# One block-diagonal product for the relative scores of two heads, placed behind the turned blocks

## The edit

The table `rel` of E's differences (48 rows of 254 columns, stored twice for the two partition halves) becomes a block-diagonal one of 128 rows and 2 x 254 columns, cleared first. One matmul over all 128 partitions then gives the relative products of an even and an odd head for one block of queries, where two matmuls over 48 partitions gave those of one head for two blocks. The step stands at the end of the list of a window instead of its start, with the same lead number, on TensorE and on ScalarE; the order of indices g, the buffer's second axis and the waits follow from that. The row form in HBM, its 382 columns and the number of transfers of each kind stay. Below, the renaming of the literal 4 to the constant RELS is left out.

```diff
@@ -457,16 +458,17 @@
     def put(*what):
         found[what] = len(found)
 
-    windows(([(LEAD_REL, 1, lambda g: put("r", g))] if A else [])
-            + [(0, 1, lambda g: put("s", g, 0)), (0, 1, lambda g: put("s", g, 1)),
-               (0, 1, lambda g: put("s", g, 2)), (0, 1, lambda g: put("s", g, 3)),
-               (LEAD_TURN, WIN, lambda g: put("t", g // WIN))])
+    windows([(0, 1, lambda g: put("s", g, 0)), (0, 1, lambda g: put("s", g, 1)),
+             (0, 1, lambda g: put("s", g, 2)), (0, 1, lambda g: put("s", g, 3))]
+            + ([(LEAD_REL, 1, lambda g: put("r", g))] if A else [])
+            + [(LEAD_TURN, WIN, lambda g: put("t", g // WIN))])
     return found
 
 
 def relative_parts(nc, emb, rel, identF):
 
-    s, give_back = semaphores(nc, "e_in e_turned e_copied e_diff e_high e_low e_placed")
+
+    s, give_back = semaphores(nc, "e_in e_cleared e_turned e_copied e_diff e_high e_low e_placed")
     with ExitStack() as ctx:
         raw = ctx.enter_context(nc.sbuf_tensor("e_raw", [P, 2, HD], F32))
         eT = ctx.enter_context(nc.sbuf_tensor("e_T", [HD, 2 * P], F32))
@@ -478,11 +480,12 @@
             def _(sp):
                 sp.dma_start(raw[:, 0, :], emb[0:P, :]).then_inc(s["e_in"], 16)
                 sp.dma_start(raw[0:NREL - P, 1, :], emb[P:NREL, :]).then_inc(s["e_in"], 16)
+                sp.wait_ge(s["e_cleared"], 1)
                 sp.wait_ge(s["e_low"], 1)
                 for p in range(2):
                     for at, part in enumerate((0, 1, 0)):
                         row = 64 * p + at * HD
-                        sp.dma_start(rel[row:row + HD, :].bitcast(F32),
+                        sp.dma_start(rel[row:row + HD, p, :].bitcast(F32),
                                      parts[:, part, :].bitcast(F32)).then_inc(s["e_placed"], 16)
                 sp.wait_ge(s["e_placed"], 16 * 6)
 
@@ -495,6 +498,7 @@
 
             @block.vector
             def _(dve):
+                nc.vector.memset(rel[:, :, :].bitcast(F32), 0.0).then_inc(s["e_cleared"], 1)
                 dve.wait_ge(s["e_turned"], 1)
                 nc.vector.tensor_copy(eT[:, 0:NREL], pt[0:HD, :, :].rearrange("p a b -> p (a b)")[:, 0:NREL]).then_inc(s["e_copied"], 1)
                 dve.wait_ge(s["e_copied"], 1)
...
@@ -545,8 +549,8 @@
         mT = sb("mT", [2 * HG * 4, P], F32R)
         if A:
             mpart = sb("mpart", [P, 2, HG * 4, 3])
-            rel = sb("rel", [P, NREL2], F32R)
-            relsb = sb("relsb", [P, 4, 2, REL])
+            rel = sb("rel", [P, 2, NREL2], F32R)
+            relsb = sb("relsb", [P, RELS, 2, REL])
             bias = sb("bias", [P, BIASES, 2, 3 * P])
             near = sb("near", [P, BANDS, HG, 4, 3 * P])
             relative_parts(nc, emb, rel, identF)
@@ -571,10 +575,10 @@
         def of_relative(g):
 
             u, j = divmod(g, WIN)
-            return u, 2 * (j // 4) + 1 - j % 2, 2 * ((j % 4) // 2)
+            return u, 2 * (j // 4), j % 4
 
         def relative_of(u, h, qb):
-            return WIN * u + 4 * (h // 2) + 2 * (qb // 2) + 1 - h % 2
+            return WIN * u + 4 * (h // 2) + qb
 
         def reduced(u, h, qb):
 
@@ -619,13 +623,12 @@
                 def store_relative(g):
                     sp.wait_ge(s["tail_ready"], g + 1)
                     sp.dma_start(RR[(g // WIN) % 2, 2 * (g % WIN):2 * (g % WIN) + 2, :, P + 1:P + 1 + REL]
-                                 .rearrange("q p c -> p q c"), relsb[:, g % 4, :, :]).then_inc(s["rel_out"][g % 4], 16)
+                                 .rearrange("q p c -> p q c"), relsb[:, g % RELS, :, :]).then_inc(s["rel_out"][g % RELS], 16)
 
                 def load_relative(g):
-                    sp.wait_ge(s["rel_out"][g % 4], 16 * (g // 4 + 1))
+                    sp.wait_ge(s["rel_out"][g % RELS], 16 * (g // RELS + 1))
                     if g >= BIASES:
-                        u, h, qb = of_relative(g - BIASES)
-                        sp.wait_ge(s["max_free"], reduced(u, h, qb + 1))
+                        sp.wait_ge(s["max_free"], reduced(*of_relative(g - BIASES)))
                     base = RR[(g // WIN) % 2, 2 * (g % WIN):2 * (g % WIN) + 2, :, :]
                     src = bass.AP(tensor=base.tensor, offset=base.offset + P - 1,
                                   ap=[[RELROW - 1, P], [P * RELROW, 2], [1, 3 * P]])
@@ -754,15 +757,12 @@
 
                 def relative(g):
                     u, h, qb = of_relative(g)
-                    row = 64 * (h % 2)
                     if g % WIN == 0:
                         pe.wait_ge(s["qs_in"][u % BODY], 96 * (u // BODY + 1))
                     wait(pe, s["pe_free"], at_ring["r", g] - RING + 1)
-                    for k in range(2):
-                        last = nc.tensor.matmul(pE[:, at_ring["r", g] % RING, k * NREL2:(k + 1) * NREL2],
-                                                qs[row:row + K2, u % BODY, h // 2, (qb + k) * P:(qb + k + 1) * P],
-                                                rel[row:row + K2, :], start=True, stop=True)
-                    last.then_inc(s["pe_full"], 1)
+                    nc.tensor.matmul(pE[:, at_ring["r", g] % RING, 0:2 * NREL2],
+                                     qs[:, u % BODY, h // 2, qb * P:(qb + 1) * P],
+                                     rel[:, :, :].rearrange("p k c -> p (k c)"), start=True, stop=True).then_inc(s["pe_full"], 1)
 
                 def weigh(g):
                     u, w, (_, jj, _) = place(g)
@@ -785,12 +785,11 @@
                                      ms[:, :, :].rearrange("p s r -> p (s r)").bitcast(F32),
                                      identF[:, :], start=True, stop=True).then_inc(s["pe_full"], 1)
 
-                windows(([(LEAD_REL, 1, relative)] if A else [])
-                        + [(0, 1, scores(0)), (LEAD_MAX, 1, maximum(1, 0)), (0, 1, scores(1)), (LEAD_MAX, 1, maximum(1, 1))]
+                windows([(0, 1, scores(0)), (LEAD_MAX, 1, maximum(1, 0)), (0, 1, scores(1)), (LEAD_MAX, 1, maximum(1, 1))]
                         + ([(0, 1, near_scores(0)), (0, 1, near_scores(1))] if A else [])
                         + ([(-1, 1, weigh)] if A else [])
                         + [(0, 1, scores(2)), (LEAD_MAX, 1, maximum(0, 0)), (0, 1, scores(3)), (LEAD_MAX, 1, maximum(0, 1))]
-                        + ([(0, 1, near_scores(2)), (0, 1, near_scores(3))] if A else [(-1, 1, weigh)])
+                        + ([(0, 1, near_scores(2)), (0, 1, near_scores(3)), (LEAD_REL, 1, relative)] if A else [(-1, 1, weigh)])
                         + [(LEAD_TURN, WIN, turn_max)])
 
             @block.vector
@@ -821,7 +820,7 @@
                         nc.vector.reduce_max(mpart[:, u % 2, at, 1:2], second[:, 0:far], AX.X)
                         dve.wait_ge(s["bias_in"][r % BIASES], 16 * (r // BIASES + 1))
                         nc.vector.tensor_tensor_reduce(out=near[:, u % BANDS, h, qb, lo:lo + len(blocks) * P],
-                                                       in0=second[:, far:HALF], in1=bias[:, r % BIASES, qb % 2, lo:lo + len(blocks) * P],
+                                                       in0=second[:, far:HALF], in1=bias[:, r % BIASES, h % 2, lo:lo + len(blocks) * P],
                                                        scale=1.0, scalar=-3.0e38, op0=ALU.add, op1=ALU.max,
                                                        accum_out=mpart[:, u % 2, at, 2:3]).then_inc(s["max_free"], 1)
                     if w % 4 == 3:
...
@@ -908,10 +907,10 @@
                     wait(act, s["od_out"][u % 2], 16 * (u // 2))
                     nc.scalar.copy(osb[:, u % 2, :], pO[:, :]).then_inc(s["ot_copied"], 1)
 
-                windows(([(LEAD_REL, 1, copy_relative)] if A else [])
-                        + [(0, 1, exp(0))] + ([] if A else [(-WIN - 1, WIN, copy_out)]) + [(0, 1, exp(1))]
+                windows([(0, 1, exp(0))] + ([] if A else [(-WIN - 1, WIN, copy_out)]) + [(0, 1, exp(1))]
                         + ([(-WIN, WIN, copy_out)] if A else [])
-                        + [(0, 1, exp(2)), (0, 1, exp(3)), (LEAD_TURN, WIN, copy_max)])
+                        + [(0, 1, exp(2)), (0, 1, exp(3))] + ([(LEAD_REL, 1, copy_relative)] if A else [])
+                        + [(LEAD_TURN, WIN, copy_max)])
     give_back()
 
 
```

More of the change, by code:

```diff
@@ L41 @@
 VW = 2 * HD
-REL = NREL - 1 + P
 RELROW = 512
@@ L433 @@
 K2M = KZ + 2
-NREL2 = NREL - 1
 HEADS = (0, 2, 1, 3)
@@ L439 @@
 BANDS = 3
+NREL2 = NREL - 1
 BIASES = 8
+RELS = 4
+REL = NREL2 + P
 SUMS = 2 * 2 * HG * HALF // P
@@ L521, in attend @@
     if A:
-        names, rings = names + " far_max tail_ready band_ready", dict(rings, rel_out=4, bias_in=BIASES)
+        names, rings = names + " far_max tail_ready band_ready", dict(rings, rel_out=RELS, bias_in=BIASES)
     s, give_back = semaphores(nc, names, **rings)
@@ L855, in tail @@
                     pool.wait_ge(s["pe_free"], at_ring["r", g] + 1)
-                    nc.gpsimd.tensor_copy(relsb[:, g % 4, :, NREL2:REL],
```

(9 more changed lines are left out.)

## The computation

```python
scores = einsum('bhqd,bhkd->bhqk', q, k)
pos = arange(T)
dist = clip(pos[None, :] - pos[:, None], -127, 127) + 127
R = E[dist]                                   # E is 255 x 16
bias = einsum('bhqd,kqd->bhqk', q, R)
attn = softmax(scores + bias, axis=-1)
out = einsum('bhqk,bhkd->bhqd', attn, v)
```

## Where the time went without the edit

| what | value |
| --- | --- |
| median of 3 runs | 4873.29 us |
| the profiled execution, its own time | 4861.18 us |
| its span | 4859.4 us |
| TensorE (PE) busy in the span | 4305.6 us, 89% |
| VectorE (DVE) busy | 3387.3 us, 70% |
| ScalarE (ACT) busy | 2869.8 us, 59% |
| first and last relative product | 262.2 and 2061.0 us |
| 400 to 700 us: PE, DVE, ACT busy of 300 | 299.19, 238.98, 228.35 us |

### One profiled run, no edit

The page is one execution under the profiler, slowest core; times in us unless marked ns, Lnnn a source line. Parts: engine busy times, 40 slices in busy tenths (PEclk is TensorE's granted clock), DMA queues, the critical chain, the costliest instruction groups (busy, mean ns, idle before and its releaser), DMA issues. The chain is left out here.

```text
span 4859.4 us, 78132 instructions
## 1 busy us (share of the span) xinstructions
PE 4305.6 (89%) x26090; PEld 2297.0 (47%) x26090; DVE 3387.3 (70%) x7327; ACT 2869.8 (59%) x5516; POOL 1409.4 (29%) x1694
## 2 busy tenths in 40 slices
PE   7679999999999999968797859999999999965991
PEld 4345555555555555547464533333333333345661
DVE  5467777777777778737123869999999999935223
ACT  2247777777777777746111216888888888854110
POOL 3334444444444444416102850000000000016005
PEclk9769999999999999988898978999999999987996
DMA  6678888888888888835453751222222222132555
GB/s 213 207 238 259 264 271 251 264 258 272 264 262 265 258 259 262 261 102 196 155 176 118 284 179 53 68 63 64 68 65 62 65 68 68 49 114 103 184 177 155
DMA packets 589436, 846.02 MB, mean 174 GB/s; under 512 B 67895, under 2 KB 467247, under 8 KB 589080
## 3 DMA queue, kind: packets, MB, share of 16 engines
q1 hardware_dynamic: 576792, 808.74, 54.6%
q0 software_dynamic: 12288, 32.80, 2.2%
HBM read 466.57 MB, written 375.41 MB: 173 GB/s over the span
## 5 line engine op out<-in xcount | busy, mean ns | idle before, releaser
L888 ACT ACTIVATE Aa_probs<-Aa_pE 128x512 f32<-128x512 f32 x2048 | 1120.6, 605 | 445.8 <-PE Aa_pE L714 400.1
L813 DVE TENSOR_REDUCE Ba_nm<-Ba_pM 128x1 f32<-128x1024 f32 x1024 | 1204.4, 1218 | 133.6 <-PE Ba_pM L737 133.6
L888 ACT ACTIVATE Ba_probs<-Ba_pE 128x512 f32<-128x512 f32 x2048 | 1065.8, 605 | 238.0 <-PE Ba_pE L691 230.3
L816 DVE TENSOR_REDUCE Aa_mpart<-Aa_pM 128x1 f32<-128x512 f32 x1024 | 704.3, 688 | 385.3 <-PE Aa_pM L749 374.3
L737 PE MATMUL Ba_pM<-Ba_ks,Ba_qs 62*128 62x512 f32 x2048 | 818.7, 473 | 47.8 <-DMA Ba_ks<-kb_parts 44.0
L749 PE MATMUL Aa_pM<-Aa_ks,Aa_qs 62*128 62x512 f32 (+3 forms) x2688 | 839.9, 397 | 5.8 <-DMA Aa_ks<-ka_parts 2.2
L691 PE MATMUL Ba_pE<-Ba_qs,Ba_ks 64*128 64x512 f32 x2048 | 746.8, 446 | 52.9 <-ACT Ba_probs L888 23.2
L699 PE MATMUL Aa_pE<-Aa_qs,Aa_ks 64*128 64x512 f32 (+3 forms) x2048 | 648.4, 376 | 4.6 <-DMA Aa_qs<-maxima 3.0
L691 PEld LDWEIGHTS Ba_pE<-Ba_qs,Ba_ks 64*128 64x128 f32 x2048 | 338.0, 185 | 637.4 <-ACT Ba_probs L888 553.9
L699 PEld LDWEIGHTS Aa_pE<-Aa_qs,Aa_ks 64*128 64x128 f32 x2048 | 336.3, 184 | 509.9 <-ACT Aa_probs L888 491.5
L775 PE MATMUL Aa_pO<-Aa_probs,Aa_vals 128*32 128x512 f32 x4096 | 546.4, 605 | 9.5 <-ACT Aa_probs L888 6.9
(11 more groups left out here) (247 smaller groups left out, 4792.5 us busy)
## 6 DMA issues: line engine op xcount, KB each, us to landing
Aa_bias<-relative_rows SPq DMA_DIRECT2D x512, 384.0 KB, 5.6
relative_rows<-Aa_relsb SPq DMA_DIRECT2D x512, 382.0 KB, 5.5
Aa_qs<-q_parts SPq DMA_DIRECT2D x384, 64.0 KB, 3.8
Aa_ks<-ka_parts SPq DMA_DIRECT2D x192, 128.0 KB, 5.8
Ba_qs<-q_parts SPq DMA_DIRECT2D x384, 64.0 KB, 2.3
Ba_ks<-kb_parts SPq DMA_DIRECT2D x192, 128.0 KB, 4.5
q_parts<-Ap_parts SPq DMA_DIRECT2D x32, 512.0 KB, 2.8
attended<-Aa_osb SPq DMA_DIRECT2D x64, 256.0 KB, 6.2
```

Source lines behind the costliest of these rows:

```text
L813: nc.vector.reduce_max(nm[:, u % 2, at:at + 1], both, AX.X, negate=True).then_inc(s["max_free"], 1)
L816: nc.vector.reduce_max(mpart[:, u % 2, at, 0:1], first, AX.X).then_inc(s["max_free"], 1)
L888: nc.scalar.activation(probs[:, g % 2, HEADS[n], :], pE[:, at_ring["s", g, n] % RING, :], ACT.Exp).then_inc(s["pe_free"], 1)
```

## On the chip

Change in run time: +0.37%.

| | before | after |
| --- | --- | --- |
| median, us | 4872.6 | 4892.95 |
| runs | 8, 4860.97 to 4882.34 | 8, 4879.59 to 4900.55 |
| span of the profiled execution, us | 4859.4 | 4894.3 |
| TensorE (PE) busy, us | 4305.6 | 4338.0 |
| instructions | 78132 | 77111 |

The kernel became slower: ratio 1.0037, 95% interval 1.0025 to 1.0049, which is some 18 us, between 12 and 24; the two medians of the table are 20.4 us apart. It has 512 products and 512 weight loads fewer and TensorE is busy for longer.

A forecast was written before the change was run, and what follows sets the result against it. TensorE was taken to bound attention A. Gains of 16 us in 320 windows with transposes and 6 us in the other 192, together about 22 us, gave 4851 us, between 4805 and 4890; faster by over 0.2% had chance 0.6.

The forecast's parts named there:

- I put the new cost at 0.20 us in the 320 windows with transposes.: Attention A, windows with transposes: relative products cost 0.20 us instead of 0.25, which gives 16 us.
- the bare stream of 508 columns: New product on TensorE: at 0.43 ns a column, 508 columns take 0.22 us, so the stream alone saves little.
- the load that goes away: TensorE, relative products: one weight load and one start are saved; 512 weight loads go in 512 windows.
- The gain in the other 192, held by ScalarE, at 0.03 us.: Attention A, windows without transposes: ScalarE busy 2.57 of 2.75 us, so little can be won; gain of 6 us.
- The order of the ring, the DMA count and the bytes stay.: Outside the products: ring order, DMA count and bytes were claimed unchanged; no time was put on them.
- The strongest way to the other side: Wide product in 320 windows costs 0.33 us instead of 0.25: 26 us more, 4899 us; slower was given 0.2.
- the drain: TensorE must drain both partition halves before and after the wide product, exposing 0.11 us of start: 0.08 us more a window.

## Afterwards

### Why the prediction was wrong

**The main cause of the outcome.** The kernel became some 18 us slower, and 13.6 us of that lie inside attention A, a stage of 512 windows, one for a block of 128 keys each, 320 with transposed blocks and 192 without. By the lengths of the windows the loss has two parts of about the same size. First, the product over 128 partitions ran beside nothing: with the wide product alone, at its old place, the stage took 12.8 us more, of which 6.4 were one stall of VectorE that the changed kernel's trace does not have, so 6.4 us are the product's. Run over 48 partitions instead of 128, with the same 508 columns, three windows in sixteen without transposes fell from 2.80 us back to 2.73. Second, the later place of the step shifts GpSimd's short copy that fills the tail of the relative rows: with the place alone, and the narrow products, the stage took 6.5 us more. With that copy cut to one column, the window in sixteen in which the row maxima are transposed fell from 4.51 and 4.59 us back to 4.36 and the stage by 5.8 us; the same cut in the kernel before left this window at 4.36.

Whole times support the sum and not the shares: they give the wide product alone a ratio of 1.0033 (10 to 22 us) and the place alone 1.0008 (-1 to 9 us), and they hold stalls and stretches outside the stage that vary between executions. The other 4 us of the 18 were not found; the interval of 12 to 24 us has room for none and for more.

**"I put the new cost at 0.20 us in the 320 windows with transposes."** This is the step that failed: the forecast took 0.05 us a window off the cost of the relative products, 16 us in all. It put the new cost even below the 0.22 us that it had worked out for the bare stream of 508 columns. The old pair of products cost 0.25 us there, by starts, for the same 508 columns, so at most 0.03 us a window was open to win, an estimate of 10 us from these rows. The new product costs the same 0.25: transposes to wide product 0.63 us, wide product to the next 0.41, the scores to the next transposes 0.67, together 1.71, less 0.80 and 0.66 for the same stretch without relative products. TensorE's weight loads around it:

```profile
1011.98 0.19 PEld L763 LDWEIGHTS Aa_pE<-Aa_rel,Aa_qs 128*128 128x128 f32 x1
1012.42 0.18 PEld L702 LDWEIGHTS Aa_pE<-Aa_qs,Aa_ks 64*128 64x128 f32 x1 [0.24 <-issue]
```

Its load starts during the last of the transposes, which also use all partitions, and it starts 0.17 us earlier behind them than a narrow product did; but the loads for the two halves start only 0.41 us behind the product's start, for 0.22 us of stream. I subtracted the load that goes away and not the change of shape from whole array to halves, which comes behind the wide product now and came behind the transposes before. The 16 us expected came out as none, and two windows in sixteen, of 3.91 us, lost 0.03 to 0.04; with the place alone they lost 0.04 to 0.05, so this loss has no single cause.

**"The gain in the other 192, held by ScalarE, at 0.03 us."** The sign was wrong: 6 us expected as a gain came out as 6 us of loss. ScalarE's busy share is no bound on a loss, and it did not even show that ScalarE held these windows. In the kernel before it stood in one of them for TensorE's scores:

```profile
1027.56 1.08 ACT L888 ACTIVATE Aa_probs<-Aa_pE 128x512 f32<-128x512 f32 x2 [0.20 <-PE Aa_pE L699]
```

The window in sixteen in which ScalarE is never idle stayed at 2.89 us. Before, a narrow product in one half started together with a product of scores in the other. The wide product takes 0.43 us from start to start with nothing beside it, and three windows in sixteen went from 2.73 and 2.74 us to 2.80 and 2.81: 0.2 us in sixteen, 6 us in the stage.

**"The order of the ring, the DMA count and the bytes stay."** True of the banks, and I stopped there. Seen around the loop the step kept its neighbours on TensorE, but its index came one window later, and GpSimd's list, which the diff does not edit, has the tail copy of that index ahead of its pass over the stored scores. So a copy of 0.40 us entered in front of the pass just when VectorE converts and subtracts the maxima. The next maximum started 0.84 or 0.92 us into the window and not 0.68, and the window's length followed: 4.36 us became 4.51 and 4.59, 32 times, which is 6 us.

**The strongest way to the other side** was the drain, that TensorE must finish both halves before and after the wide product, priced at 26 us in the windows with transposes. That TensorE loses its overlap of the two halves is right, and the place was not: there the new product cost the same 0.25 us as the old pair, not 0.33, and the loss came in the windows without transposes. That its time, 4899 us, was near the measured 4892.95 is luck: half of the loss in the stage came from another cause.

The Trainium skill (TensorE: Matmul & The Clock Gate, Part 3, "The mechanism") says that a weight load overlaps products in flight only when the row group differs. The trace agrees behind the wide product, where the loads for the halves start 0.41 us after it. The load of the wide product itself, at 1060.66 and thus during the transposes that started at 1060.50, does not: it overlapped products on the same rows, and the product started at 1060.69. Here the measurement decides.

### What to carry to other kernels

Before two products in different partition halves are merged into one over all partitions, look at what starts together with them: where the halves run in pairs, the merged product takes time of its own. Here it cost no more than the old pair only next to products that use the whole array too. An expected cost should also be held against the bare stream: what lies below it can't come out. When a step moves by one index in a list, follow that index through every engine's list, the unedited ones as well: a short copy that comes ahead of another operation can shift a third engine. A span that repeats is better compared by its windows, which agree here to some 0.01 us from repeat to repeat, than by whole times, which spread by 20.

### What the runs showed of the hardware

VectorE's small subtraction with two inputs in SBUF, started behind an elementwise operation of GpSimd, did not end before that operation in any of the traces: it took 0.48 us and ended with GpSimd's 0.61 us operation, and 2.03 us where it met the 2.11 us one. Of the 64 subtractions of the changed kernel the 31 that met no operation of GpSimd took 0.17 or 0.18 us, and in attention B, where GpSimd has no such pass, the median is 0.17 us. The Trainium skill (GPSIMD Engine Reference, section 1, Specifications, "SBUF interfaces") names this contention, for VectorE instructions with two SBUF inputs or in a two-port mode; the trace agrees, and the type conversion of the maxima, with one input, was also stretched, from 0.17 to 0.27 or 0.40 us, beside the tail copy. Behind one such stall, in which TensorE was busy for 1.31 of 3.00 us, its granted clock fell from 1.00, the 2.4 GHz level, to 0.50, the 1.2 GHz level: 2.1 us of delay of VectorE's next maximum became 6.4 us. In the kernel before with a short tail copy the same delay became 3.5 us, with 0.68 and then 0.97 granted.

Products in the two partition halves do not start in the order of the program: at 1007.58 the first relative product started, at 1007.59 a product of scores that stands behind both relative products in the list, and the second relative product at 1007.81.
